# The second batch's output projection in split fp32r parts instead of float32, in a transformer layer on eight cores

## What was changed

`ctx @ Wo` of the second batch becomes three fp32r products for each of its 16 float32 ones. The first batch's stays in float32. ScalarE makes the high parts (four blocks of Wo, three of the context; the fourth is written directly by the instruction that adds the bias of V), VectorE the low parts, of which the last in slot 8 of END, ahead of `first_w1` in its queue. The parts lie in buffers that held parts of Wq, Wk, Wv and x. A sum of x columns on GpSimd (`SUM_X_AT`) moves two slots ahead.

```diff
-            then.enter_context(nc.sbuf_tensor("below_x1_sum", [P, 4, NC, D], F32R))
+            then.enter_context(nc.sbuf_tensor("below_x1_sum", [P, 6, NC, D], F32R))
...
+        self.wo_parts = (wq_hi, wk_hi)
+        self.ctx_parts = (self.x_lo, wv_hi)
...
-def project_part(pe, hand, e, t, blocks):
-
-    NC = 4
+def project_first(pe, hand, t, c):
+
+    mm = pe.matmul(hand.psum[:, PROJECT_BANK[0][t], :], hand.ctx[0][:, c, t * P:(t + 1) * P], hand.wo[:, c, :],
+                   start=False, stop=(c == 3), skip_group_check=True)
+    if t == NT - 1:
+        mm.then_inc(hand.wo_read.sem, 1)
+    elif c == 3:
+        mm.then_inc(hand.projected.sem, 1)
+
+
+def project_last(pe, hand, t, blocks):
+
     for c in blocks:
-        mm = pe.matmul(hand.psum[:, PROJECT_BANK[e][t], :], hand.ctx[e][:, c, t * P:(t + 1) * P], hand.wo[:, c, :],
-                       start=False, stop=(c == NC - 1), skip_group_check=True)
-        if c == NC - 1:
+        for k, (low, w) in enumerate(((0, 0), (1, 0), (0, 1))):
+            mm = pe.matmul(hand.psum[:, PROJECT_BANK[1][t], :], hand.ctx_parts[low][:, c, t * P:(t + 1) * P],
+                           hand.wo_parts[w][:, c, :], start=False, stop=(c == 3 and k == 2), skip_group_check=True)
+        if c == 3:
             mm.then_inc(hand.projected.sem, 1)
...
-    SUM_X_AT = (20, 22, 24, 26)
+    SUM_X_AT = (18, 20, 22, 24)
+    WO_HIGH_AT, WO_LOW_AT = (44, 46, 48, 51), (51, 52, 54, 56)
+    CTX_HIGH_AT, CTX_LOW_AT = (50, 52, 57), (52, 53, 57)
...
+                        if t == 0:
+                            hand.wo_lo.wait(pe, c)
+                            hand.ctx_lo.wait(pe, c)
+                        project_last(pe, hand, t, (c,))
...
+            def late_highs(b, slot):
+
+                if slot in WO_HIGH_AT:
+                    c = WO_HIGH_AT.index(slot)
+                    if c == 0:
+                        act.wait_ge(hand.wo_in, 16 * 2)
+                        proj_done.wait(act, b, qk_order.index(("q", 3)))
+                    act.activation(hand.wo_parts[0][:, c, :], hand.wo[:, c, :], ACT.Copy).then_inc(hand.wo_hi.sem, 1)
+                if slot in CTX_HIGH_AT:
+                    c = CTX_HIGH_AT.index(slot)
+                    if c == 0:
+                        hand.x1_made.wait(act, NC - 1)
+                    if c == 2:
+                        ctx_done.wait(act, b, NG - 1)
+                    act.activation(hand.ctx_parts[0][:, c, :], hand.ctx[1][:, c, :], ACT.Copy).then_inc(hand.ctx_hi.sem, 1)
...
-                        to = rsumT[:, :] if pb < B - 1 else hand.ctx[1][:, pg, :]
+                        to = (rsumT[:, :] if pb < B - 1 else hand.ctx[1][:, pg, :] if pg < NG - 1
+                              else hand.ctx_parts[0][:, pg, :])
...
+                    if mode == LAST and slot in WO_LOW_AT:
+                        c = WO_LOW_AT.index(slot)
+                        hand.wo_read.wait(dve, c)
+                        hand.wo_hi.wait(dve, c)
+                        dve.tensor_tensor(hand.wo_parts[1][:, c, :], hand.wo[:, c, :], hand.wo_parts[0][:, c, :].bitcast(F32),
+                                          ALU.subtract).then_inc(hand.wo_lo.sem, 1)
+                    if mode == LAST and slot in CTX_LOW_AT:
+                        c = CTX_LOW_AT.index(slot)
+                        hand.ctx_hi.wait(dve, c)
+                        dve.tensor_tensor(hand.ctx_parts[1][:, c, :], hand.ctx[1][:, c, :],
+                                          hand.ctx_parts[0][:, c, :].bitcast(F32), ALU.subtract).then_inc(hand.ctx_lo.sem, 1)
+                    if mode == END and slot == 8:
+                        ctx_done.wait(dve, b, 0)
+                        dve.scalar_tensor_tensor(hand.ctx_parts[1][:, NC - 1, :], rsumT[:, :], bv_col[:, NC - 1:NC],
+                                                 hand.ctx_parts[0][:, NC - 1, :].bitcast(F32), ALU.add, ALU.subtract)\
+                            .then_inc(hand.ctx_lo.sem, 1)
...
             for t in range(NT):
-                project_part(pe, hand, 1, t, (NC - 1,))
+                if t == 0:
+                    hand.wo_lo.wait(pe, NC - 1)
+                    hand.ctx_lo.wait(pe, NC - 1)
+                project_last(pe, hand, t, (NC - 1,))
```

More of the change, by code:

```diff
@@ L157, in __init__ @@
         self.ctx_in, self.wo_in, self.late_in, self.x0_in = sem("ctx_in"), sem("wo_in"), sem("late_in2"), sem("x0_in")
-        self.x1_made = count("x1_made")
+        self.x1_made, self.wo_read = count("x1_made"), count("wo_read")
+        self.wo_hi, self.wo_lo, self.ctx_hi, self.ctx_lo = (count(n) for n in ("wo_hi", "wo_lo", "ctx_hi", "ctx_lo"))
         self.projected, self.y_done, self.aggregated = count("projected"), count("y_done"), count("aggregated")
@@ L217, in add_rows @@
     j = NT * e + t
-    hand.projected.wait(dve, j)
+    if j == NT - 1:
+        hand.wo_read.wait(dve, 3)
+    else:
+        hand.projected.wait(dve, j - (j >= NT))
     dve.tensor_tensor(hand.y[e][:, t, :], hand.psum[:, PROJECT_BANK[e][t], :], hand.bo_rows[:, :], ALU.add)\
@@ L1098, in body @@
                             turn_input(pe, hand, ident, 0, t)
-                        project_part(pe, hand, 0, t, (c,))
+                        project_first(pe, hand, t, c)
                     if mode == LAST and NT * j + i == TURN_AT:
@@ L1115, in body @@
                             ctx_done.wait(pe, b, NG - 1)
-                        project_part(pe, hand, 1, t, (c,))
+                        if t == 0:
+                            hand.wo_lo.wait(pe, c)
+                            hand.ctx_lo.wait(pe, c)
+                        project_last(pe, hand, t, (c,))
                     if mode == END and NT * j + i in (5, 6):
@@ L1121, in body @@
                         turn_input(pe, hand, ident, 1, t)
-                        project_part(pe, hand, 1, t, range(NC - 1))
+                        project_last(pe, hand, t, range(NC - 1))
                     if mode in WHOLE:
@@ L1225, in body @@
                         late_loads(b, slot)
+                        late_highs(b, slot)
                     if mode == LAST and slot in NORMALIZE_AT:
```

## What the kernel has to compute

```
scale, shift = split(silu(sin_emb(timestep)) @ W_ada + b_ada)
x = _ln(src) * (1.0 + scale) + shift
q, k, v = (x @ Wq + bq), (x @ Wk + bk), (x @ Wv + bv)      # 16 heads of 32
scores = q / sqrt(32) @ k.T + attention_bias, masked
ctx = softmax(scores) @ v
x = x + (ctx @ Wo + bo)                                    # the change acts on ctx @ Wo
h = _ln(x) * g2 + beta2
ff = _gelu2(h @ W1 + b1) @ W2 + b2
x = x + ff
out = x with pairs of columns rotated by theta and phi     # per batch
```

## Where the time went without the edit

| | us |
|---|---|
| time, median of 2 runs (487.5 and 514.55) | 501.03 |
| the profiled execution's own time | 466.14 |
| its span, first to last instruction, slowest core | 464.4 |
| spans of the 8 cores | 460.4 to 464.4 |
| TensorE matmul busy | 417.6 (90%) |
| VectorE busy | 324.2 (70%) |
| ScalarE busy | 278.2 (60%) |
| GpSimd busy | 278.7 (60%) |
| float32 products with Wo (L201), both batches, 64 records | 31.7 |

### Profiler output for the unedited kernel

One profiled execution on the slowest core, in us unless ns is written; L12 is line 12 of the kernel. 1 busy time (PEld: TensorE's weight loads), 2 busy tenths in 40 slices (PEclk: granted clock), 3 DMA queues, 4 the chain that ended last, 5 costly groups with the idle time before them and its releaser, 6 DMA issues. The chain is left out here.

```text
span 464.4 us, 6878 instructions; the slowest of 8 cores (460.4 to 464.4 us)
## 1 busy us (share of the span) xinstructions
PE 417.6 (90%) x2120; PEld 302.1 (65%) x2120; DVE 324.2 (70%) x665; ACT 278.2 (60%) x608; POOL 278.7 (60%) x191
## 2 busy tenths in 40 slices
PE   0754989998999999999999989599999999989995
PEld 0132768675777768675656547377788877878874
DVE  3469889767886868686767389967766988752205
ACT  1242595787887877796767747635635464435524
POOL 0259037899998767567992151157666877534553
PEclk9976799999999999999999999989999999999999
DMA  5988069968898999999830328133432322645672
GB/s 135 310 265 264 1 184 281 273 209 234 251 294 248 249 277 302 264 295 294 267 119 0 92 75 249 52 127 109 138 119 86 136 69 68 195 143 184 229 225 90
DMA packets 50936, 85.95 MB, mean 185 GB/s; under 512 B 7634, under 2 KB 16850, under 8 KB 50644
## 3 DMA queue, kind: packets, MB, share of 16 engines
q1 hardware_dynamic: 33764, 52.48, 36.9%
q10 hardware_dynamic: 17136, 33.03, 24.6%
HBM read 61.90 MB, written 12.58 MB: 160 GB/s over the span
## 5 line engine op out<-in xcount | busy, mean ns | idle before, releaser
L920 POOL TENSOR_TENSOR biasm<-biasm,maskb 128x1024 f32<-128x1024 f32 x64 | 138.3, 2180 | 55.4 <-DMA biasm<-in_fside_Bx16xSxS 55.2
L1743 PE MATMUL psum<-w_ring,g_hi 128*128 128x512 f32 x224 | 72.0, 391 | 1.2 <-POOL g_lo L1912 1.2
L1715 PE MATMUL psum<-h_others,w_ring 128*128 128x512 f32 x240 | 61.5, 402 | 6.9 <-DVE columns L2070 4.5
L1081 PE MATMUL psum<-k_rows,q_rows 96*128 96x512 f32 x128 | 60.8, 475 | 0.5 <-DVE negmax L1352 0.5
L1352 DVE CUSTOM_DVE_ANT_0 prob_last<-psum,biasm 128x512 f32<-128x512 f32 x64 | 43.4, 686 | 22.0 <-PE psum L1081 17.3
L1715 PEld LDWEIGHTS psum<-h_others,w_ring 128*128 128x128 f32 x240 | 45.5, 193 | 19.9 <-issue 9.1
L1188 ACT ACTIVATE probT<-psum 128x512 f32<-128x512 f32 x64 | 38.1, 596 | 32.3 <-PE psum L1130 19.7
L1352 DVE CUSTOM_DVE_ANT_0 prob_first<-psum,biasm 128x512 f32<-128x512 f32 x64 | 43.4, 685 | 16.5 <-PE psum L1081 13.3
L1130 PEld LDWEIGHTS psum<-ident,prob_first 128*128 128x128 f32 x256 | 34.8, 140 | 29.4 <-issue 12.0
L1130 PE MATMUL psum<-ident,prob_first 128*128 128x128 f32 x256 | 49.4, 274 | 3.8 <-ACT probT L1188 1.4
L1253 ACT ACTIVATE prob_last<-prob_last,negmax 128x512 f32<-128x512 f32 x64 | 45.7, 715 | 8.6 <-DVE negmax L1352 8.6
(11 more groups left out here) (184 smaller groups left out, 842.9 us busy)
## 6 DMA issues: line engine op xcount, KB each, us to landing
biasm<-in_fside_Bx16xSxS ACTq DMA_DIRECT2D x59, 512.0 KB, 5.8
w_parts<-w_ring SPq DMA_DIRECT2D x16, 512.0 KB, 2.9
w_ring<-w_parts SPq DMA_DIRECT2D x16, 512.0 KB, 4.5
turned_out<-in_L_cond_W SPq DMA_DIRECT2D x16, 256.0 KB, 3.3
k_rows<-k_hi SPq DMA_DIRECT2D x56, 64.0 KB, 5.0
q_rows<-q_hi SPq DMA_DIRECT2D x56, 64.0 KB, 4.9
g_later<-in_L_cond_W SPq DMA_DIRECT2D x12, 256.0 KB, 4.8
biasm<-in_fside_Bx16xSxS SPq DMA_DIRECT2D x5, 512.0 KB, 10.0
```

Source lines behind the costliest of these rows:

```text
L920: pool.tensor_tensor(tile, tile, maskb[:, 2 * half:2 * half + 2, :], ALU.add).then_inc(masked.sem, 1)
L1081: pe.matmul(ps_score[:, (TL * sb_ + n) % NS, :], stacked[0][sg % 2][:, sj % GH, si * P:(si + 1) * P], stacked[1][sg % 2][:, sj % GH, :], s ...
L1715: mm = pe.matmul(ps[:, bank, :], w1r[:, r % WR, w, cols], part_of_h(hand, h, n, c), start=(c == 0 and k == 0 and not onto), stop=(c == 1 a ...
L1743: mm = pe.matmul(ps_out[:, t, :], part_of_g(low, k)[:, cols], w2r[:, k % VR, w, :], start=(m == 0 and n == 0), stop=(m == NF - 1 and n == 2))
```

## Measured

Run time went up by 1.4%.

The changed kernel is slower by 1.4%: ratio to the kernel before 1.0136, 95% interval 1.0096 to 1.0176, which is 6.4 us (4.5 to 8.3) of 470. Its median is 477.33 us (474.11 to 479.06, 11 runs), with ten runs of the kernel before between 469.31 and 514.76 around it, among them the two of 487.5 and 514.55 that stood ahead of the prediction. Some executions of any of these kernels run with a lower granted clock on one half of the chip and take longer (487.5 and 514.55 are two of them): ratios leave them out, and for two of the experiments, where nearly all executions were such, no total is given. The profiled execution took 476.09 us.

What follows compares the result with a forecast made beforehand. TensorE was taken as fullest where the change acts, but its queue as not ending attention, and the block boundary as deciding at the end. +0.4 +1.9 -0.25 gave about +2 us (+0.4%); likeliest 500 us, range 469 to 512.

Steps and rivals of the forecast that it cites:

- Step 1: Slots 54 to 59, TensorE 97% busy: six cheaper products save 1.1 us at most.
- Step 2: Ahead of slot 58: seven copies on ScalarE and seven subtractions on VectorE, 4.9 us on either, delay TensorE 1.5 us.
- Step 3: Block boundary: VectorE waits for ScalarE's bias instruction, subtracts, then makes nine W1 pieces, about 1.9 us later.
- Step 4: After the boundary: VectorE's first addition follows after 0.25 us less; the following ones are paced by VectorE itself.
- the products saved in END: END, ahead of the boundary: the six products saved lie in TensorE's idle time and give nothing.

## Review

### Why the prediction was wrong: a wait in series taken for spare engine time, and the clock behind it

The prediction said about 2 us slower, +0.4%; the change made it 6.4 us slower (ratio 1.0136, 1.0096 to 1.0176). The direction was right, and so was the cost at the boundary of the two blocks. The step that failed is the delay by the conversions at the end of attention, put at 1.5 us where the runs show 3.4 to 5.0. The gain behind the boundary had the wrong sign, and the moved sum on GpSimd was put at nothing. The absolute time, 477.33 us, lies in the range of 469 to 512 and far from its centre of 500, which came from two timed runs of the kernel before, 487.5 and 514.55, that the later ones (from 469.31 on) did not bear out.

**The main cause.** Splitting the operands puts conversions in the queues of ScalarE and VectorE at two places where they wait for one another, and TensorE, idle meanwhile, often restarts at the lower clock. In medians of eight cores: 3.3 us between slot 50 of the second batch and slot 2 of END (19.59 to 22.89), 2.2 at the boundary of the two blocks, from VectorE's last scaling of the context to TensorE's first product (5.08 to 7.24), 0.5 from there to VectorE's fourth addition of rows (5.17 to 5.69), 0.5 in the rest. Another 1.1 us was lost earlier, in slots 18 to 34 (21.66 to 22.72), where no conversion stands.

**Step 1, the saving of the products: right in kind, forecast somewhat too large.** The prediction gave 1.1 us for six products in slots 54 to 59. With the split products alone, and no conversion, the stretch took 18.77 us instead of 19.59: 0.82. The Trainium skill, in "FP8 and Floating Point Precision", section "TensorE Precision Notes", says that true fp32 takes four passes through the array. The traces fit that: three float32 products took 2.74 us, 0.91 each, and the nine fp32r ones of the changed kernel that replace them 2.32 (272.58 to 274.90), 0.26 each.

**Step 2, the delay by the conversions ahead of END: the step that failed, 1.5 us against 3.4 to 5.0** (22.14 and 23.75, the two ends of the changed kernel's cores, less the 18.77 with the products alone). The prediction named what TensorE would wait for, the parts and the copies of transposed probabilities behind them, but took its size from the added work of 4.9 us against each engine's free time in 10 us, 2.6 on VectorE and 1.7 on ScalarE. Free time is not what limits most: the parts of block 2 are a chain. VectorE scales the context, ScalarE adds the bias (256.98), then does an exponential that stands in its queue, then copies the high part (258.30), then VectorE subtracts (258.95), then TensorE may start (259.79), 2.1 us after it had run out of work. With that one copy and that one subtraction left out, the stretch fell from 22.14 to 20.12 us and the wait was gone. With four of VectorE's other subtractions left out instead, it fell only to 21.83 and the wait stayed at 2.0, though the scaling came 1.1 us sooner; VectorE then stood idle 1.35 us ahead of the subtraction. So 2.0 of the 3.4 us hang on one pair in the wrong slot, and the other twelve conversions ahead of END cost 1.35 together (20.12 less 18.77). Moving the products of block 2 two slots later helped by 0.5 us at most (21.64 for 22.14 where the clock stayed up): TensorE then stood 2.17 us for a copy of transposed probabilities which lay behind the same subtraction in VectorE's queue.

The rest, 1.5 to 1.6 us on four of eight cores (23.63 to 23.75 instead of 22.14), is the clock. On such a core TensorE stood 2.1 us and then ran at a mean granted clock of 0.66 for 5 us, so partly at 1.2 GHz. With the copy and the subtraction of block 2 left out, and the wait gone, no core lost this (20.11 to 20.14 us).

**Step 3, the boundary: right.** The prediction said 1.9 us, because VectorE would wait for ScalarE's bias instruction ahead of its nine pieces of W1. Measured 2.0 to 2.2 on five cores, 2.2 in the median. With the subtraction moved behind the pieces the boundary shrank from 7.24 to 5.90 us on equal work; with block 3 in float32 and no such subtraction it was 5.09. What the prediction missed is that the new order lets a late load through: in the kernel before, a piece of W1 that reached ScalarE over 1 us later than on the others cost nothing (on two cores, 5.08 and 5.09 all the same), in the changed one three cores with a late load had 8.0, 9.0 and 9.05 us.

**Step 4, behind the boundary: wrong sign.** The prediction gave 0.25 us for the faster last products; with the clock at full speed they would give 0.17 (5.00 us to the fourth addition on one core with the products alone, 5.17 on five cores before). But TensorE had been idle 5.3 us in the median by then, and the products started 0.42 us apart instead of 0.23; the fourth addition came 0.52 us later in the median and 0.18 in the mean (three cores of the kernel before were late there too), not earlier. On core 4 the granted clock, third figure from the end of the row, was:

```profile
280.00:285.00 5.00, 5.00 (x13) 3.84 (x13) 3.71 (x10) 0.00 (x0) 0.21 (x1) 0.50 0.80 205
```

That is 1.2 GHz throughout. The Trainium skill, in "TensorE: Matmul & The Clock Gate", section "What's actually happening", says that the throttled state is the default and that activity releases it; this row, and the 0.96 of the next 5 us on the same core, agree. By that rule a product saved just ahead of a forced wait can cost time, since it only lengthens the idleness. The runs point that way without settling the size. With block 3 back in float32 the boundary and the products behind it were those of the kernel before, but TensorE had been idle 3.16 us instead of 2.14, and the fourth addition came after 6.05 us instead of 5.51 in the mean. With the products alone changed, also after 3.16 us, one core of eight came through without loss (5.00 us), and five did in the kernel before (5.16 or 5.17); the means are 5.54 and 5.51, so what the cheaper products save there was lost to the clock. The prediction had said that the products saved in END "lie in TensorE's idle time and give nothing"; that they give nothing held, that they do no harm is doubtful.

**Left out: the moved sum, put at nothing.** The change starts GpSimd's sum of x columns two slots sooner, and the prediction has no term for it. Slots 18 to 34 take 1.06 us longer in the median (21.66 to 22.72), and just as much with the products alone and no conversion (22.71). In the trace GpSimd waits for TensorE's last product of the Q projection (2.09 us on core 0), sums, and adds the mask late, and VectorE waits for that tile (2.47 us). No run put the sum back alone, so the cause is read from the order of instructions and not shown by an edit.

**What stays open.** The end of the kernel, from the fourth addition on, took 183.2 to 183.8 us on all cores of the kernel before and up to 186.0 in changed ones. On the core with 186.0 the granted clock in 305 to 315 us was 0.59 and then 0.73, on one with 183.6 it was 1.00 and 0.66, so the clock has a part in it; why it stays low longer there was not tested. Nor was the time ahead of slot 50, but for slots 18 to 34: ScalarE's widening of the sums in slot 50 began at a median of 243.2 us in the profile before and 245.9 in the one after, but at 243.2 again with the last subtraction moved, and the cores of one run differ by up to 12 us (239.9 to 251.7 with the products alone).

### What to carry to other kernels

Don't price added conversions by an engine's free share alone: write down which engine hands each operand to which, and what else stands in each queue between the hand-overs, since a copy and a subtraction, 1.3 us of work, placed right behind their own input cost 2.0 us here, and twelve others, 7.8 us of work whose inputs were mostly there long before, cost 1.35. Never put an instruction that waits for another engine ahead of work that is ready: one subtraction moved behind nine ready pieces took 1.3 us off the boundary and made it deaf to late loads. Give a term to every small move that comes with a change, on engines off the critical path too: one sum moved two slots ahead on GpSimd goes with 1.1 us. A saving on TensorE just ahead of a wait lengthens its idle time, so ask what the clock will be when it starts again.

### What was not expected of the hardware

- An idle time of TensorE of 2.1 us at the end of a busy stretch was followed by a lower clock on four of eight cores in the changed kernel, on seven with only the last subtraction moved (the same program up to there), and on three in the kernel before, at the boundary (2.14 us idle, then a granted clock of 0.66 over 5 us). One of 3.16 us, with the products alone changed, was followed by a late fourth addition on seven of eight (5.22 to 5.69 instead of 5.00), and one of 5.1 to 7.1 us on all eight of the changed kernel (5.68 or 5.69).
- In the changed kernel the stretch from slot 50 to slot 2 of END had on the eight cores nearly two values only, 22.14 to 22.15 and 23.63 to 23.75 us, by whether the clock fell behind its 2.1 us wait. A median over cores hides this; a list of the cores shows it.
- A product at the lower clock counts as busy for longer (a record of 0.63 us against 0.39), so TensorE's busy time rose by 1.6 us (417.6 to 419.2) although sixteen products became cheaper.
